# Expert-weight pieces moved from chunk 0 to chunks 4 and 8 of a recurrent-attention and mixture-of-experts kernel

## The edit

Only the table of pieces changes. Its entries for the chunks 0 to 15 were 2, 4, 4, 3, 4, 3, 4, 3, 4, 3, 4, 3, 4, 3, 0, 0 and are now 2, 2, 4, 3, 4, 4, 4, 3, 4, 4, 4, 3, 4, 3, 0, 0; both add up to 48. Two pieces leave ScalarE's chunk 0 (entry 1), and one each joins its chunks 4 and 8 (entries 5 and 9).

```diff
-PIECES = [2, 4] + [4 if n % 2 == 0 else 3 for n in range(2, NT - 2)] + [0, 0]
+PIECES = [2, 2] + [4 if n % 2 == 0 or n in (5, 9) else 3 for n in range(2, NT - 2)] + [0, 0]
```

## What the kernel has to compute

```python
# x: (1, 2048, 512); 8 heads of 64
xn = layernorm(x, gamma, beta)
w = sigmoid(xn @ Wx @ Ww + bw); k = xn @ Wk; v = xn @ Wv; r = sigmoid(xn @ Wr)
state = (1 - w_t)[..., None] * state + k_t[..., None] * v_t[..., None, :]   # scan over t
y_t = einsum('bhs,bhst->bht', r_t, state)
x = layernorm(x + y @ Wo)
probs = softmax(x @ gate_w.T); top_w, top_i = top_k(probs, 2); top_w /= sum(top_w)
for e in range(12):
    out += (silu(x @ w1[e].T) * (x @ w3[e].T)) @ w2[e].T * cw[:, e:e + 1]
x = layernorm(x + out)
```

## Where the time went without the edit

| | us |
|---|---|
| median of 3 runs | 752.11 (747.5 to 753.06) |
| profiled execution, its own time | 753.63 |
| its span | 751.4 |
| PE busy | 718.8 (96%) |
| DVE busy | 495.6 (66%) |
| ACT busy | 353.6 (47%) |
| POOL busy | 305.1 (41%) |

### Profiler output for the unedited kernel

How to read it: one execution, slowest core, us unless ns; L and a number is a source line. 1 busy time by engine, 2 the same in 40 slices (tenths; PEclk the granted TensorE clock), 3 DMA queues, 4 the chain that set the end, 5 groups by cost and what they waited for, 6 DMA issues and landing times. The chain is left out here.

```text
span 751.4 us, 17863 instructions
## 1 busy us (share of the span) xinstructions
PE 718.8 (96%) x6231; PEld 523.0 (70%) x6232; DVE 495.6 (66%) x1086; ACT 353.6 (47%) x727; POOL 305.1 (41%) x336
## 2 busy tenths in 40 slices
PE   9999899999999999999999988999999999999994
PEld 4777677777878778787776877666666666666641
DVE  3857868879788797896877476444444444444477
ACT  4865654756556666685664532222222222222264
POOL 0564465464654645645411002244433444344210
PEclk9999899999999999999999799999999999999998
DMA  8824365354552545545410026455465555522865
GB/s 336 310 77 145 120 213 171 100 171 135 198 182 85 180 145 169 183 139 185 140 72 16 29 103 223 166 197 208 150 224 214 208 210 199 206 84 85 335 239 194
DMA packets 40123, 126.77 MB, mean 169 GB/s; under 512 B 4224, under 2 KB 4608, under 8 KB 38144
## 3 DMA queue, kind: packets, MB, share of 16 engines
q1 hardware_dynamic: 31024, 99.49, 37.9%
q0 software_dynamic: 6880, 22.55, 8.9%
q10 hardware_dynamic: 2160, 3.93, 1.4%
HBM read 81.13 MB, written 44.83 MB: 168 GB/s over the span
## 5 line engine op out<-in xcount | busy, mean ns | idle before, releaser
L1109 DVE COPY_PREDICATED ST<-msk,pS 128x256 f32<-128x256 uint8 x224 | 121.2, 570 | 53.0 <-issue 24.6
L766 POOL TENSOR_TENSOR piece_parts<-piece,piece_parts 128x1024 f16<-128x1024 f32 x48 | 104.3, 2174 | 97.6 <-ACT piece_parts L711 93.6
L1602 PE MATMUL pH<-ring,xgh 128*128 x344 | 103.1, 300 | 4.4 <-issue 2.3
L1603 PE MATMUL pH<-ring,xgh 128*128 x344 | 102.9, 299 | 0.0
L1604 PE MATMUL pH<-ring,xgl 128*128 x344 | 102.9, 299 | 0.0
L760 POOL TENSOR_TENSOR RL<-RL,AM 128x256 f32<-128x256 f32 x96 | 72.3, 753 | 73.0 <-ACT RL L703 66.5
L1913 POOL DMA_INDIRECT y_scratch<-ysb,sidx x43 | 42.7, 993 | 129.9 <-DVE ysb L1818 127.0
L404 PE MATMUL pS<-RL 64*128 64x64 f32 (+2 forms) x1536 | 91.2, 269 | 0.0
L404 PEld LDWEIGHTS pS<-RL 64*128 64x128 f32 (+1 forms) x1536 | 86.4, 182 | 2.2
L1802 DVE TENSOR_TENSOR hid<-pH,sil 128x320 f32<-128x320 f32 x43 | 21.1, 492 | 95.8 <-issue 48.9
L744 DVE TENSOR_TENSOR RL<-RL,AM 128x256 f32<-128x256 f32 x96 | 70.5, 734 | 10.8 <-ACT RL L690 8.9
(11 more groups left out here) (256 smaller groups left out, 1548.0 us busy)
## 6 DMA issues: line engine op xcount, KB each, us to landing
piece<-in_w_experts SPq DMA_DIRECT2D x48, 512.0 KB, 5.0
w_split_scratch<-piece_parts SPq DMA_DIRECT2D x48, 512.0 KB, 3.9
ring<-w_split_scratch SPq DMA_DIRECT2D x12, 2048.0 KB
yin<-y_scratch SPq DMA_DIRECT2D x16, 512.0 KB, 13.0
out_x<-X SPq DMA_DIRECT2D x8, 512.0 KB, 2.8
x_scratch<-X ACTq DMA_DIRECT2D x15, 256.0 KB, 2.0
X<-in_x SPq DMA_DIRECT2D x2, 1536.0 KB, 17.7
RL<-in_wxT SPq DMA_DIRECT2D x4, 256.0 KB, 5.2
```

The costliest lines, as they stand in the source:

```text
L766: g.tensor_tensor(piece_parts[buf][:, 1, :], piece[buf][:, :], piece_parts[buf][:, 0, :], ALU.subtract).then_inc(piece_lo, 1)
L1109: v.copy_predicated(out[:, :, :, 0 if lv == 0 else 1, :], msk[:, lv, :, :].rearrange(shape, m=m), pS[:, :, lv * S:(lv + 1) * S].rearrange( ...
L1602: pe.matmul(p[:, 0, 0:F], xgh[par][:, k, :], wh, start=(k == 0), stop=False)
L1603: pe.matmul(p[:, 0, 0:F], xgh[par][:, k, :], wl, start=False, stop=False)
```

## Forecast, written ahead of the run

TensorE was taken to bound the kernel where the change acts. A 5.4 us gain in chunk 0 less 4.2 us for the added pieces gave 1.2 us less, from 752.1 to 750.9 us, range 747.0 to 753.8.

## On the chip

Run time stayed within half a per cent, down by 0.48%.

| | before | after |
|---|---|---|
| median, 20 runs each, side by side | 749.39 us (746.14 to 755.04) | 746.12 us (744.73 to 751.27) |
| profiled execution, its own time | 753.63 | 746.08 |
| its span | 751.4 | 743.9 |
| PE busy | 718.8 | 712.6 |
| DVE busy | 495.6 | 492.9 |

The ratio is 0.9952, 95% interval 0.9930 to 0.9974: faster by about 3.6 us (as between the means; 3.3 us between the medians), three times the 1.2 us that were forecast. The median of before over 20 runs lies 2.7 us under that of the three runs that stood ahead of the prediction, so the ratio says more than the two absolute numbers.

A forecast was written before the change was run, and what follows sets the result against it.

The forecast's parts named there:

- What bounds the stretch: End of chunk 0: GpSimd's subtractions of pieces three and four delay VectorE's decay products and low half of y; TensorE idles 3.70 us.
- The gain in chunk 0: End of chunk 0: removing both subtractions saves 5.99 us at most, counted as 5.4 because TensorE will then wait for the mask.
- 2.29 us of slow TensorE: After chunk 0's gap: state read to first masked-score product takes 7.90 us against 5.61; this excess was to go too.
- The price of the two added pieces: Ends of chunks 4 and 8: each fourth piece's subtraction holds VectorE about 2.1 us, little hidden, 4.2 us in all.
- The side that was named for a faster kernel: Chunks 4 and 8: the new pieces fall into slack and most of the 5.4 us stays, near 747 us.

## Looking back

### Why the prediction fell short

**What bounds the stretch: right.** It was said that at the end of chunk 0 GpSimd's third and fourth subtraction hold VectorE's decay products, that the low half of y comes late by that, and that TensorE idles 3.7 us for it. The kernel that leaves all pieces where they were and moves only these two subtractions past the decay products showed it: the products took 2.4 us instead of 5.9, the gap shrank to 0.19 us and the next masked product (the matrix product that takes VectorE's masked scores) came 4.9 us earlier, although ScalarE still waited 3.0 and 2.3 us for the loads. The main cause of the gain is this: two 2.1 us subtractions no longer stand across VectorE's decay products. The page "SBUF — State Buffer" of the Trainium skill, section "Who interferes with whom", says that a VectorE instruction with two inputs in SBUF contends with a GpSimd instruction that reads SBUF and that the second to start is fully blocked. The trace agrees, to the point that an 8-element product of 0.17 us lasted 1.98 us and ended 0.02 us after the subtraction that began 0.17 us before it.

**The gain in chunk 0: 5.4 us forecast, 5.89 us in the trace.** Of these, an estimated 1.9 us come from the slow clock: before the change the mask was ready at 86.69 us and TensorE reached the masked product at 88.71, while after the change the product follows the mask by 0.14 us (82.98 to 83.12), so 88.71 - 86.83 = 1.88 us were TensorE's own. This part is not in every run, and without it the gain there would be about 4.0 us. The forecast was read from the same trace and took 2.29 us of slow TensorE as fixed, so its closeness to 5.89 is owed in part to that trace. Every trace ends in a slow stretch; one with no other slow stretch shows a mean granted clock of 0.996, and single runs of the kernel before reached 0.995, which leaves no room for such a stretch in chunk 1 (0.88 of the full clock from 77 to 81 us and 0.58 from 81 to 88, as much as 6.8 us at half clock).

**The price of the two added pieces: 4.2 us forecast, 1.26 us measured. This is the step that failed.** It was argued that a fourth piece in chunks 4 and 8 holds VectorE for about a whole subtraction, 2.1 us each, if it falls on the decay products or on the low half of y, with little hidden. The row it was judged by, the last decay product of 0.17 us in chunk 4, hid that the third subtraction already lay on the five before it there (3.78 us instead of 1.45). The fourth mostly fell elsewhere. In chunk 4 the subtraction began with the last decay product, and so met the low half of y, which it did not hold (0.69 us with it and without), and then VectorE's first product for the keys and receptances of the next chunk, which lasted 1.65 us instead of 0.41. From the last decay product to the first mask 3.36 us passed instead of 2.03, 1.33 more. But the decay products were done 2.06 us ahead of TensorE's state read (the product that adds the carried state to y) instead of 1.53, so that 0.53 of it was given back. The third subtraction did not bring this: it ended 2.67 us after the first decay product began, before the change and after. By the traces it was GpSimd's own 1.02 us product: it had followed the third subtraction onto the decay products and now comes after the fourth, and the five middle decay products took 3.25 us instead of 3.78. That leaves the 0.79 us. In chunk 8, where the third subtraction also began ahead of the first decay product and no longer behind it, it was 1.56 more against 1.09 back, 0.47 us. With both pieces left out the chunks 0 to 14 took 1.45 us less than in the changed kernel, near the same price. With the fourth subtraction alone moved later, so that it ran beside the masked copies, the product took 0.42 us again and the distance from state read to masked product fell from 6.40 and 6.08 to 5.36 us in both chunks, so it was this subtraction and not ScalarE's extra cast. That the low half of y is free of it was to be had from its operands: it reads one input from PSUM and one from SBUF, and the same section of the Trainium skill says that a VectorE instruction with at most one SBUF input, outside the two-port modes, does not contend with GpSimd; 0.69 us beside a running subtraction agrees.

**The sum.** By the traces, chunks 0 to 14 took 335.74 us before and 331.47 after: 4.27 us less, which is 5.89 - 0.79 - 0.47 and smaller shifts of -0.17, -0.37 and +0.18 us elsewhere. Without the 1.9 us of slow clock it would be about 2.4. The timed gain, 3.3 us between the medians, lies between the two. The 4.2 - 1.26 = 2.9 us charged too much for the added pieces are most of what parts the forecast of 1.2 us from the 4.27 us of the traces. The forecast time, 750.9 us, lies 4.8 us above the measured 746.12: 2.7 of these are its start, a median of three runs at 752.11 us where 20 runs gave 749.39, and 2.1 the gain.

**The side that was named for a faster kernel came true in part.** It was said that the new pieces might fall into slack and most of the gain stay, near 747 us. Most of it stayed, 4.27 of 5.89 us in the traces. But the pieces did not fall into slack: each still drew out a VectorE product, by 1.24 and 1.45 us, and only part of that was won back. That 746.12 lies near 747 is partly luck, as the figure was counted from 752.1 us; from 749.4 the same step gives 744.0.

**What the profiles of the two kernels overstate.** Their spans differ by 7.5 us. Of that, 4.8 us lie between chunk 14 and chunk 15 (27.82 us against 22.98), where TensorE ran at 0.56 of its full clock from 410 to 420 us before the change and at 1.00 after it. From there to the end it was the changed kernel that took 1.3 us longer (326.6 us against 325.3), with nothing changed either; its trace shows two short slow stretches (0.66 from 425 to 430 us, 0.74 from 440 to 445) where that of before shows one (0.66 from 435 to 440). The same 27.8 us came in a second trace of the kernel before (with bounded waits in the expert stage) and with the kernel that only relieves chunk 0, and the same 23.0 us in four other kernels, among them two that keep the four pieces of chunk 0. So it comes and goes from trace to trace, with the change and without it. Over the runs it may still count: the mean granted clock was 0.988 over 31 runs of before and 0.992 over 20 runs of after, and among runs at 0.990 or more the means are 748.03 us (15 runs) and 746.21 us (17 runs), 1.8 us apart. Another 23 runs of before, on another chip, had a mean of 0.989, and those at 0.990 or more a mean of 747.22 us (9 runs), 1.0 us apart, so this is a rough figure. How often the change itself spares such a stretch stays open. Between the two forms with bounded counts the times, 0.1% apart, did not resolve the difference either.

### What to carry to other kernels

When one engine's instruction lasts ten times its usual time, look for an instruction of a neighbour that ends at the same moment: the wait is inside the duration and no list of waits names it. Before charging an added instruction for what it may hold, place it on the timeline from what releases it (here a load that is issued only when the buffer is free), check the operands of each instruction that it will meet, and see what it pushes back on its own engine. Where there is a choice, put such work beside instructions with one input in PSUM: here the masked copies took 4.54 us with a subtraction beside them and 4.51 without.

### What the hardware showed beyond what was expected

The masked copies, which read their scores from PSUM, and the low half of y ran at their usual 4.5 and 0.69 us beside a subtraction, while products with both inputs in SBUF were drawn out past its end (0.41 to 1.65 and 1.87 us, 0.17 to 1.98 us, 1.21 to 2.92 us). GpSimd's products drew them out too: the five middle decay products took 1.45 us with GpSimd idle, 1.97 beside a GpSimd product of 1.3 us, 3.25 beside a subtraction and 3.78 beside a subtraction with a product behind it.

TensorE's clock fell to the lower of its two levels, 1.2 of 2.4 GHz, for most of 81 to 88 us behind the 3.7 us gap (granted 0.58 and 0.59 in two traces) and stayed at 1.00 in the one trace where dummy products filled it. The page "TensorE: Matmul & The Clock Gate" of the Trainium skill, in "What's actually happening", has the engine throttled unless activity releases it; the two traces with the gap agree. In chunks 14 and 15 the clock also fell (0.56 from 410 to 420 us) behind a stretch with 8.34 of 10 us busy and no gap over 1.42 us, and in the changed kernel, with 8.35 of 10 us busy and a gap of 1.37 us, it did not.
